# A two-layer transformer stack: the first half's expert down products start three slots earlier, GpSimd's down splits start later, and a chain of slots is one shorter

## The edit

Four constants or waits change. The chain of the second half has six slots instead of seven, so everything behind `SHARED_AT[1]` moves up by one slot. `DOWN_SLOTS` begin at slot 32 instead of 35: the groups of tile 0 stand in slots 32 to 35, those of tile 1 in 36 to 39. The transposes of tile 0 go to banks 0 and 1 instead of 4 and 5, once all 64 exponentials of the attention are done, as banks 4 and 5 still serve it (bank 5 holds the last head's values). GpSimd waits for the third hidden block of the first half (the shared expert for tiles 0 and 1 and the first expert, which needs the first router's weights) before it makes the down weights' low parts.

```diff
-CHAINS = [5, 7]
+CHAINS = [5, 6]
...
-DOWN_SLOTS = {VALUES_AT[1] + 1 + N_GROUPS * t + g: (t, g) for t in range(2) for g in range(N_GROUPS)}
+DOWN_SLOTS = {VALUES_AT[1] - 2 + N_GROUPS * t + g: (t, g) for t in range(2) for g in range(N_GROUPS)}
...
-    b_ps_t = [bank[4 + i][:].rearrange("p (k n) -> p k n", n=P) for i in range(2)]
+    def b_ps_t(t, g):
+
+        return bank[(0 if t == 0 else 4) + g % 2][:].rearrange("p (k n) -> p k n", n=P)
...
+        pool.wait_ge(b_hid_ready, 3)
         for g, k in enumerate(GROUPS):
             pool.wait_ge(bdn_hi_made, g + 1)
             pool.tensor_tensor(bdn_lo[:, k.start:k.stop, :], bdn_raw[:, k.start:k.stop, :],
...
         if t == 0:
-            pe.wait_ge(b_hid_ready, BANKS_LATE)
+            pe.wait_ge(a_probs_ready, 2 * UNITS0)
...
         for k in GROUPS[g]:
-            last = pe.transpose(b_ps_t[g % 2][:, k - GROUPS[g].start, :], b_hid[:, t % 3, k * P:(k + 1) * P], ident[:])
+            last = pe.transpose(b_ps_t(t, g)[:, k - GROUPS[g].start, :], b_hid[:, t % 3, k * P:(k + 1) * P], ident[:])
```

More of the change, by code:

```diff
@@ L1063, in b_high_hT @@
         k = GROUPS[g]
-        act.activation(b_hT[0][:, k.start:k.stop, :], b_ps_t[g % 2][:, 0:len(k), :], ACT.Copy).then_inc(hT_hi, 1)
+        act.activation(b_hT[0][:, k.start:k.stop, :], b_ps_t(t, g)[:, 0:len(k), :], ACT.Copy).then_inc(hT_hi, 1)
     def b_first_silu(act, n):
@@ L1126, in b_low_hT @@
         k = GROUPS[g]
-        dve.tensor_tensor(b_hT[1][:, k.start:k.stop, :], b_ps_t[g % 2][:, 0:len(k), :],
+        dve.tensor_tensor(b_hT[1][:, k.start:k.stop, :], b_ps_t(t, g)[:, 0:len(k), :],
                           b_hT[0][:, k.start:k.stop, :].bitcast(F32), ALU.subtract).then_inc(hT_lo, 1)
```

## The program it belongs to

```python
x = x + L0_attn(layernorm(x))     # 16 heads of 16, 4 key groups, rope, causal, f16
x = x + L0_ffn(layernorm(x))      # the stage of this change
x = x + L1_attn(layernorm(x))     # 16 heads of 128
x = x + L1_ffn(layernorm(x))      # 8 experts, top 2

def L0_ffn(x, Wg_s, Wu_s, Wd_s, Wg, Wu, Wd, Wr, br, rb):
    def swiglu(x, Wg, Wu, Wd):
        return silu(x @ Wg) * (x @ Wu) @ Wd         # Wg, Wu: 256 x 176, Wd: 176 x 256
    probs = sigmoid(x @ Wr + br + rb)
    top_v, top_i = top_k(probs, 2)
    w = one_hot(top_i) weighted by top_v / sum(top_v)
    return swiglu(x, Wg_s, Wu_s, Wd_s) + sum(swiglu(x, Wg[e], Wu[e], Wd[e]) * w[e] for e in range(8))
```

## Where the time went without the edit

| what | us |
|---|---|
| median of three runs | 361.16 |
| the profiled execution's own time | 361.6 |
| its span (slowest core, 1) | 359.9 |
| spans of all cores | 359.1 to 359.9 |
| PE / DVE / ACT / POOL busy | 325.9 / 281.8 / 241.1 / 166.0 |
| first router on DVE, from L223 to the end of L243 | 58.10 to 62.76 |
| second router on DVE, from L223 to the end of L243 | 107.48 to 109.76 |
| the second half's attention output products (L971, L973) | 89.73 to 91.55 |
| the residual addition behind them (L840) | 93.87 to 94.55 |
| down products of the first half (L1351) | 92.25 to 110.6 |

### Profiler output for the unedited kernel

The page is one execution under the profiler, slowest core; times in us unless marked ns, Lnnn a source line. Parts: engine busy times, 40 slices in busy tenths (PEclk is TensorE's granted clock), DMA queues, the critical chain, the costliest instruction groups (busy, mean ns, idle before and its releaser), DMA issues.

```text
span 359.9 us, 6774 instructions; the slowest of 8 cores (359.1 to 359.9 us)
## 1 busy us (share of the span) xinstructions
PE 325.9 (91%) x2191; PEld 269.6 (75%) x2191; DVE 281.8 (78%) x764; ACT 241.1 (67%) x537; POOL 166.0 (46%) x146
## 2 busy tenths in 40 slices
PE   7878765796999999988999999999999999898995
PEld 2356444685889999865888898888898888785885
DVE  5889979785566737979888888988888988746886
ACT  2778772482236324867888888888888778876842
POOL 4289767032005100265556664457664519222544
PEclk9999999698699999999999999999999999999999
DMA  6999334244500000176752222334421212000001
GB/s 117 312 287 261 89 78 91 56 75 128 158 0 3 1 2 3 37 171 174 175 149 58 58 60 59 89 89 118 117 59 42 53 37 61 0 2 0 1 3 58
DMA packets 27430, 29.97 MB, mean 83 GB/s; under 512 B 17954, under 2 KB 19204, under 8 KB 27268
## 3 DMA queue, kind: packets, MB, share of 16 engines
q1 hardware_dynamic: 27396, 29.55, 32.2%
HBM read 17.48 MB, written 0.52 MB: 50 GB/s over the span
## 4 chain that ended last, share of the span: by engine, by line
PE 65%; DVE 17%; ACT 7%; issue 4%; DMA 3%; SPq 1%; POOL 0%; DVEq 0%; POOLq 0%; ACTq 0%
PE bank L1815 11%; PE bank L1899 9%; PE bank L1930 8%; PE bank L1950 6%; PE bank L1323 6%; PE bank L1865 6%; PE bank L1917 5%; PE bank L1351 5%; DVE a_nmax L811 3%; PE bank L2316 2%; ACT a_probs L722 2%; DMA a_scales<-in_a 2%; PE bank L1338 2%; DVE b_hid L1147 1%; DVE c_cross L1688 1%
## 5 line engine op out<-in xcount | busy, mean ns | idle before, releaser
L1552 POOL TENSOR_TENSOR c_turn<-c_raw,cosT 128x512 f32<-128x512 f32 (+1 forms) x32 | 45.0, 1408 | 90.2 <-ACT c_raw L1582 81.7
L1510 POOL TENSOR_TENSOR c_w_lo<-c_w_raw,c_high 128x512 fp32r<-128x512 f32 x32 | 49.4, 1554 | 45.6 <-ACT c_high L1504 45.6
L1930 PE MATMUL bank<-c_pT,c_v 128*128 128x512 f32 (+2 forms) x192 | 46.4, 354 | 0.0
L1815 PE MATMUL bank<-c_xT,c_high 128*128 128x512 f32 (+2 forms) x160 | 44.4, 365 | 0.4 <-issue 0.4
L1899 PE MATMUL bank<-c_qkT 128*128 128x128 f32 (+3 forms) x128 | 40.5, 437 | 4.1 <-issue 3.6
L722 ACT ACTIVATE a_probs<-bank,a_nmax 128x128 f16<-128x128 f32 (+1 forms) x64 | 31.6, 527 | 14.7 <-DVE a_nmax L811 14.1
L265 DVE CUSTOM_DVE_ANT_0 bank<-bank,causal 128x128 f32<-128x128 f32 (+1 forms) x64 | 30.9, 502 | 11.7 <-PE bank L1899 11.7
L1323 PE MATMUL bank<-b_gu_hi,b_xT 128*128 128x352 f32 x128 | 37.0, 344 | 1.3 <-DVE b_hid L1147 1.3
L1599 ACT ACTIVATE c_probs<-bank,c_nmax 128x128 f32<-128x128 f32 (+1 forms) x64 | 33.8, 528 | 6.4 <-DVE c_nmax L265 4.9
L1706 DVE TENSOR_TENSOR c_qkT<-c_turn,c_cross 128x512 f32<-128x512 f32 (+1 forms) x32 | 34.2, 1068 | 0.9 <-issue 0.3
L1734 DVE TENSOR_TENSOR c_pT<-bank,c_pT 128x512 fp32r<-128x512 f32 (+1 forms) x64 | 30.7, 480 | 4.1 <-ACT c_pT L1613 4.1
(11 more groups left out here) (287 smaller groups left out, 867.9 us busy)
## 6 DMA issues: line engine op xcount, KB each, us to landing
c_cross<-c_raw SPq DMA_DIRECT2D x60, 128.0 KB, 2.3
c_w_raw<-in_c SPq DMA_DIRECT2D x2, 2048.0 KB, 17.4
c_w_raw<-in_c SPq DMA_DIRECT2D x4, 1024.0 KB, 6.3
b_gu_raw<-in_b SPq DMA_DIRECT2D x2, 1408.0 KB, 12.0
b_dn_raw<-in_b SPq DMA_DIRECT2D x1, 1664.0 KB, 18.6
d_up_raw<-in_d SPq DMA_DIRECT2D x4, 256.0 KB, 2.9
d_dn_raw<-in_d SPq DMA_DIRECT2D x4, 256.0 KB, 2.8
xres<-x SPq DMA_DIRECT2D x4, 128.0 KB, 2.9
```

The lines of the kernel that those rows point to most:

```text
L1510: pool.tensor_tensor(head_low(h)[:, cols], head_raw(h)[:, cols], head_high(h)[:, cols].bitcast(F32), ALU.subtract).then_inc(w_lo, 1)
L1552: pool.tensor_tensor(turn[:, j, cols], raw[:, h % 2, j, cols], cosT[:, cols], ALU.mult).then_inc(qk_cos[j], 1)
L1815: last = pe.matmul(dst[:, tokens], head_part(a, h, at + c * HD1, HD1), c_xT[m][:, c, tokens], start=(k == 0), stop=(k == 3 * NC - 1))
L1930: last = pe.matmul(c_ps_z[:, j * P:S], v[a][:, (h // 2) % 2, j, (h % 2) * HD1:(h % 2 + 1) * HD1], c_pT[m][:, T_AT[j]:T_AT[j + 1]], start=( ...
```

## Measured

The kernel now needs 1.3% less time.

The changed kernel takes 0.9873 of the time before, with a 95% interval of 0.9827 to 0.9919. The forecast was 354.4 us with a range of 351.6 to 357.4 us.

What follows compares the result with a forecast made beforehand. Two places were taken to set the time: TensorE's wait at the first router and the chain behind the last values. Gains of 3.4 + 3.3 + about 0.5 us (clock), less 0.4 lost later, gave 354.4 us, range 351.6 to 357.4.

Steps and rivals of the forecast that it cites:

- The main cause: First router on VectorE: moving GpSimd's down-weight subtractions behind it saves 3.4 us, nearly all on the path.
- the chain up to the second half's shared expert: Behind the last values: moved down products fill TensorE's idle, VectorE's norm and low parts limit; shared expert about 1.1 us earlier.
- The queue behind it: Shared hidden values come 5.9 us after the shared product, not 6.6; third expert product near 108.2; chain gains 3.3 us.
- The clock behind the first router: Behind the first router: shorter TensorE idle may spare part of the low clock, perhaps 1 us; about 0.5 us in the sum.
- the rest of the program: Behind the third expert product: TensorE is saturated, so the gain should be kept, less 0.4 us lost later.

## Looking back

### Why the prediction was right, and which of its steps missed

The outcome was forecast in its direction and within its range: 354.4 us forecast, 356.6 us by the measured ratio (0.9873 times 361.2). The gain was 4.6 us where 6.8 was forecast. Most of the gain, 3.0 us, comes from one wait: GpSimd no longer subtracts the down weights beside the first router on VectorE. With that wait alone the ratio to the kernel before was 0.9916. What the moved down products and the shorter chain add is about 1.6 us, and 14 matmuls of no use in TensorE's idle, in their place, add as much (0.9869 against 0.9873).

**The main cause, right to a tenth.** GpSimd's four subtractions for the down weights' low parts ran beside the first router on VectorE, and three of the router's operations that read only SBUF waited for them: one of 16 elements with one tensor input, and two comparisons with two. Timelines of the kernel before, two GpSimd windows and then VectorE:

```profile
53.07 2.36 POOL L1033 TENSOR_TENSOR b_dn_lo<-b_dn_raw,b_dn_hi 128x1024 fp32r<-128x1024 f32 x1
...
57.71 3.11 POOL L1033 TENSOR_TENSOR b_dn_lo<-b_dn_raw,b_dn_hi 128x1024 fp32r<-128x1024 f32 x2
```

```profile
60.16 0.81 DVE L224 TENSOR_TENSOR b_r_ge<-b_r_p 128x128 f32<-128x128 f32 x1
```

The first subtraction ends at 55.43 us, and the 16-element VectorE operation that began at 54.24 us and took 1.23 us ends at 55.47. The third begins at 57.71 us and, at the same length, ends at 60.07; the comparison that began at 58.10 us ends at 60.24. The last ends at 60.82, the next comparison at 60.97. Each of the three ended 0.04 to 0.17 us behind a subtraction of GpSimd's, whatever its own length. The maxima read from PSUM kept their 0.69 us between them, and so did a reciprocal with one input in SBUF (it began at 55.50 us, beside the second subtraction, and took the 0.25 us that it takes with GpSimd silent). With the wait alone the comparison took 0.28 us, TensorE went on 3.44 us earlier on the middle core, and the kernel took 358.58 us, 3.0 us less by its ratio; I had forecast 3.4 us for this step. The Trainium skill, "SBUF — State Buffer", section "Who interferes with whom", says that a VectorE instruction with two SBUF inputs contends with a GpSimd instruction that reads SBUF, and that the one that comes second is blocked for the whole instruction. The two comparisons agree with that (2.14 and 0.81 us long, 0.28 us without GpSimd). The same work placed beside VectorE operations that read at least one operand from PSUM (61.20 to 68.92 us) did not lengthen them: those keep 0.33 and 0.40 us.

**The step that failed: the chain up to the second half's shared expert.** I said that the moved down products would fill TensorE's idle and that the shared expert would come 1.1 us earlier on top of the router's gain. It came no earlier (3.43 us in all, 3.46 of them from the router); with GpSimd's wait alone it had come 4.05 us earlier (60.66 to 56.61), so the move even cost 0.62 us up to there. The fill did bring the clock from 0.50 to 1.00, and that alone is worth 1.84 us there: with 14 matmuls of no use in the idle of the kernel before, the shared expert came that much earlier. But the move took that back: with the move and without GpSimd's wait, the shared expert stood at 60.65 us, where it was before (60.66). Against the kernel with GpSimd's wait alone, the last values come 0.84 us later and the attention's output products 2.28 us later, since down groups stand ahead of them. The residual addition stands on VectorE behind a low part that came late: on core 1 VectorE idled 3.42 us for it and added the residual at 92.75 us, though the output products had ended at 90.9. I had seen the order, but counted the groups as work that fits into idle. With output products and residual put one slot ahead in the changed kernel, the residual came 2.53 us earlier and the kernel took 355.21 us (ratio 0.9831).

**The queue behind it, right.** From the second half's shared product to its third expert product I forecast 2.2 us less: 8.2 us before (103.44 to 111.6), 5.9 us after, since fewer down products and low parts stand in between. Core 1 shows 6.04 us (107.16 less 101.12), and the wait of 1.52 us for the shared hidden block came as foreseen. To the last norm the middle core wins 1.99 us.

**The clock behind the first router, wrong in its effect.** The sum had about 0.5 us for a clock that would no longer fall behind the shorter idle. Over the first 5 us behind the idle it was 0.50 to 0.71 on all eight cores before. After the change it was 1.00 on five cores and 0.66 on three (0, 4 and 7). From the trace of the changed kernel, core 1 and then core 4:

```profile
62.35:67.35 5.00, 5.00 (x43) 4.05 (x44) 4.64 (x12) 3.24 (x8) 5.00 (x3) 1.00 0.40 72
61.50:66.50 5.00, 5.00 (x28) 3.99 (x29) 3.90 (x10) 2.90 (x7) 5.00 (x3) 0.66 0.34 75
```

Why three cores fell and five did not is not shown; TensorE's idle was 2.39 to 2.41 us on all eight. And where the clock stayed up, its gain was lost again. With GpSimd's wait alone the four cores at 1.00 idled 2.19 to 3.31 us for the transfers that turn the probabilities and the four at 0.66 only 1.13 to 1.24 us, and on the middle core 0.16 us was left of it.

**The sum, step by step.** On the middle core the router gave 3.46 us (3.4 forecast), the chain up to the shared expert with the clock lost 0.03 us (1.6 forecast), the queue gave 1.99 us (2.2 forecast), and the rest of the program gave 0.45 us (a loss of 0.4 forecast). That makes 5.87 us of 6.8. The 0.45 us are luck as far as the runs show: the same stretch differs by 0.6 us between kernels whose code there is the same.

**The slowest core, not in the sum.** The metric is the slowest core, and it gained 4.6 us, 1.3 less than the middle one. I had taken the cores to stay within 0.8 us of each other, as they lay in the profiled execution of the kernel before. That execution was an even one. In 26 others of the same kernel the cores lay 0.7 to 5.4 us apart (median 2.65), and the slowest was 0.4 to 4.5 us above the middle one; in the three of the changed kernel they lay 2.3 to 4.4 us apart, and the slowest was 1.1 to 3.1 us above. So a forecast of the slowest core from that one even trace could miss by 1 us and more from this alone, and that the change itself made the cores less even is not shown.

### What to carry to other kernels

Before filling an idle stretch with useful work, ask what stands behind it in the same engine's order: work moved ahead of a critical product delays it even where a matmul of no use in the same place would only keep the clock. Look for VectorE operations with SBUF operands whose length differs between two places of the same kernel, and for a GpSimd instruction that ends with them; let GpSimd run beside VectorE's PSUM operations instead. And before forecasting the slowest core, take the spread of the cores from several executions and not from one: here it was 0.7 us in one and 5.4 us in another of the same kernel.

### What the runs showed of the hardware that I had not expected

- The two ways to spend TensorE's idle are equal in time: 0.9938 with down products moved into it and 0.9937 with 14 useless matmuls; with GpSimd's wait as well, 0.9873 and 0.9869.
- Two things make the cores of one execution differ in this stage: the clock behind the first router, and long transfers of turned probabilities. From the first residual addition to the last values, the eight cores took 43.74 to 44.64 us before and 40.20 to 42.66 us after, in one execution each. The transfers, before and after, in the trace of core 1 (shortest, median and longest, in ns):

```profile
L593 SPq DMA_TRANSPOSE a_pT<-a_probs x18: 1163/1173/2558, 56.9 to 83.8; - x18
```

```profile
L595 SPq DMA_TRANSPOSE a_pT<-a_probs x18: 1169/1233/3240, 57.2 to 82.0; - x18
```

  The longest is two to three times the median. From the router to TensorE's last values the changed kernel's cores took 20.53 to 22.99 us. Take off each core's idle for these transfers (0 to 2.25 us), and the five cores that kept a clock of 1.00 lie at 20.27 to 20.51 us and the three that fell to 0.66 at 21.48 to 21.81 us. So core 6, with 0.23 us of idle, read its last values at 40.20 us; core 1, with 2.25 us, at 42.45; and core 4, with 1.18 us and the lower clock, at 42.66. This is worked out from the trace of one execution; no run takes either of the two away alone.
